# Four buffers and a new order in a SAGE stage, and two parts of the last layer in one block

### What is the reference?

```python
# layer 0: two SAGE convolutions (the second one is the stage that changes)
def _sage_conv(h, src, dst, Wl, bl, Wr, n_nodes):
    msg = h[src]
    agg = segment_sum(msg, dst, num_segments=n_nodes)
    deg = segment_sum(ones, dst, num_segments=n_nodes)
    agg = agg / maximum(deg, 1.0)[:, None]
    return agg @ Wl + bl + h @ Wr
h = relu(_sage_conv(x, src, dst, Wl1, bl1, Wr1, n))
h = relu(_sage_conv(h, src, dst, Wl2, bl2, Wr2, n))
# layer 3
e = (edge_feat @ We1 + be1) @ We2 + be2
msg = relu(e + node_feat[src])
pooled = segment_sum(msg, dst, num_segments=n)
# then (1 + eps) * node_feat + pooled through two linear layers with batch norm
```

### Which lines change?

In the SAGE stage the gather, own-row, residual and output buffers, and the edge product's input and output rows, go from two to four; the loop is unrolled by four, its lag goes from 6 to 8, and the operations of each engine stand in another order with other lags. In the last layer the two blocks become one: each engine runs the gather loop and then, without a meeting, the loop of the second part, which uses other PSUM banks and some of the tail's buffers. The sum is made in the buffer of the edge part, so that its next load waits for the store of the sum.

```diff
 class EdgeProduct:
-        self.rows = [kit.sb(f"ep_rows{b}", [T, G, self.A], F32, ctx) for b in range(2)]
+        self.rows = [kit.sb(f"ep_rows{b}", [T, G, self.A], F32, ctx) for b in range(ring)]
...
-            need(sp, self.turned, g - 1)
+            need(sp, self.turned, g + 1 - self.ring)
...
 def sage(kit, k, edge_attr, E):
-    LAG = 6
+    LAG = 8
+    RING = 4
...
-        XS, XD, XDT, AG, BASE, MIX, HR, XR, Y, OUT = (pair(n) for n in "XS XD XDT AG BASE MIX HR XR Y OUT".split())
+        XS, XD, XR, OUT = (bufs(n, RING) for n in "XS XD XR OUT".split())
+        XDT, AG, BASE, MIX, HR, Y = (bufs(n, 2) for n in "XDT AG BASE MIX HR Y".split())
...
-                    at, [(0, src_g.stage_ahead(pool, lambda g, h, b: [(s_turned, g - 1)], k.NG))]))
+                    at, [(0, src_g.stage_ahead(pool, lambda g, h, b: [(s_turned, g + 1 - RING)], k.NG))]), RING)
...
-                steps(sp, k.NG, LAG, lambda at: rounds(at, [(0, load), (0, edges.load(sp)), (3, load_x), (4, edges.store(sp)), (LAG, store)]))
+                steps(sp, k.NG, LAG, lambda at: rounds(at, [(0, load), (0, edges.load(sp)), (4, load_x), (5, edges.store(sp)), (LAG, store)]), RING)
...
                 steps(pe, k.NG, LAG, lambda at: rounds(at, [
-                    (2, turn_s), (1, turn_d), (2, edges.product(pe)), (3, mul_a), (1, edges.turn(pe)), (2, mul_b)]))
+                    (2, turn_d), (2, turn_s), (2, edges.turn(pe)), (3, mul_b), (3, mul_a), (3, edges.product(pe))]), RING)
...
                 steps(act, k.NG, LAG, lambda at: rounds(at, [
-                    (5, lambda g, h, b: ln.root(act, k.eps[:, 0:1], g, b)), (2, edges.take(act)), (1, edges.copy(act)),
-                    (2, copy_base), (1, copy_own), (3, relu),
-                    (5, scale)]))
+                    (4, copy_base), (7, lambda g, h, b: ln.root(act, k.eps[:, 0:1], g, b)), (2, copy_own),
+                    (4, edges.take(act)), (2, edges.copy(act)), (5, relu), (7, scale)]), RING)
...
                 steps(dve, k.NG, LAG, lambda at: rounds(at, [
-                    (2, total), (3, mix), (4, add_x), (5, lambda g, h, b: ln.invert(dve, g, b)), (4, measure)]))
+                    (4, mix), (2, total), (6, add_x), (7, lambda g, h, b: ln.invert(dve, g, b)), (6, measure)]), RING)
...
-def last_gather(kit, k, out):
+def last_layer(kit, k, out):
...
-        XS, EW, SUM = ([kit.sb(f"lg_{n}{b}", [T, W], F32, ctx) for b in range(RING)] for n in ("XS", "EW", "SUM"))
+        XS, EW = ([kit.sb(f"lg_{n}{b}", [T, W], F32, ctx) for b in range(RING)] for n in ("XS", "EW"))
...
+        XDT, MA, MB, Y = tail.XT, tail.MA, tail.MB, tail.Y
...
+        message_bank, own_bank, a_bank, b_bank, out_bank = B[4], B[5], B[6], B[7], B[0]
...
                 steps(pool, k.NG, LAG, lambda at: rounds(at, [
                     (1, src_g.fed_stage(pool, lambda g, h, b: [(added, g + 1 - RING)]))]), RING)
...
+                tail.finish(pool)
                 def put_rows(g, h, b):
...
+                def load_e(g, h, b):
+                    waits = [(stored[b], h * 16)] if not (isinstance(h, int) and h <= 0) else []
+                    kit.hold("sp", sp, *waits)
+                    sp.dma_start(tiles(EW[b]), edge_rows(k.edge_part, g, 0)).then_inc(e_in[b], 16)
+
+                def store(g, h, b):
+                    sp.wait_ge(added, g + 1)
+                    sp.dma_start(edge_rows(k.messages, g, 0), tiles(EW[b])).then_inc(stored[b], 16)
+
+                steps(sp, k.NG, LAG, lambda at: rounds(at, [
+                    (0, src_g.feed(sp)), (0, tail.load(sp)), (4, store), (LAG, tail.store(sp, out)), (1, load_e)]), RING)
                 def load_s(g, h, b):
                     need(sp, m_sum, g + 1 - RING)
-                    sp.dma_start(tiles(XS[b]), edge_rows(k.messages, g, 0)).then_inc(s_in[b], 16)
+                    kit.hold("sp", sp, (stored[b], (h + 1) * 16))
+                    sp.dma_start(tiles(SM[b]), edge_rows(k.messages, g, 0)).then_inc(s_in[b], 16)
...
             def _(pe):
+                steps(pe, k.NG, LAG, lambda at: rounds(at, [
+                    (2, tail.turn(pe)), (3, tail.project(pe)), (2, tail.hidden(pe))]), RING)
                 def message(g, h, b):
...
-        last_gather(kit, k, out)
-        kit.end_phase()
-        gin(kit, k, out)
+        last_layer(kit, k, out)
```

More of the change, by code:

```diff
@@ L144, in bn_moments @@
         for j in range(G):
-            last = nc.vector.bn_aggr(self.mv[b][:, j, :], self.stats[:, j, :])
+            last = nc.vector.bn_aggr(self.mv[b % 2][:, j, :], self.stats[:, j, :])
         last.then_inc(self.moments, 1)
@@ L166, in scale @@
         for j in range(G):
-            last = self.kit.nc.scalar.activation(out[:, j, :], x[:, j, :], ACT.Identity, bias=self.shift[b][:, j:j + 1],
-                                                 scale=self.rstd[b][:, j:j + 1])
+            last = self.kit.nc.scalar.activation(out[:, j, :], x[:, j, :], ACT.Identity, bias=self.shift[b % 2][:, j:j + 1],
+                                                 scale=self.rstd[b % 2][:, j:j + 1])
         last.then_inc(self.done, 1)
@@ L1410, with __init__ @@
 class EdgeProduct:
-    def __init__(self, kit, k, ctx, edge_attr, E, turn_bank, bank):
+    def __init__(self, kit, k, ctx, edge_attr, E, turn_bank, bank, ring):
         self.kit, self.k, self.nc, self.edge_attr, self.E = kit, k, kit.nc, edge_attr, E
@@ L1416, in __init__ @@
         self.full = k.NG - 1
-        self.rows = [kit.sb(f"ep_rows{b}", [T, G, self.A], F32, ctx) for b in range(2)]
+        self.ring = ring
+        self.rows = [kit.sb(f"ep_rows{b}", [T, G, self.A], F32, ctx) for b in range(ring)]
         self.last = kit.sb("ep_last", [T, G, self.A], F32, ctx)
         self.turned_rows = [kit.sb(f"ep_turned_rows{b}", [self.A, W], F32, ctx) for b in range(2)]
-        self.out = [kit.sb(f"ep_out{b}", [T, W], F32, ctx) for b in range(2)]
+        self.out = [kit.sb(f"ep_out{b}", [T, W], F32, ctx) for b in range(ring)]
         self.turn_bank, self.bank = turn_bank, bank
@@ L1423, in __init__ @@
             kit.sem(f"ep_{n}") for n in "clear last_in turned copied multiplied taken".split())
-        self.stored = [kit.sem(f"ep_stored{b}") for b in range(2)]
-        self.row_in = [kit.sem(f"ep_row_in{b}") for b in range(2)]
+        self.stored = [kit.sem(f"ep_stored{b}") for b in range(ring)]
+        self.row_in = [kit.sem(f"ep_row_in{b}") for b in range(ring)]
     def load(self, sp):
         def stage(g, h, b):
-            need(sp, self.turned, g - 1)
+            need(sp, self.turned, g + 1 - self.ring)
             if not (isinstance(g, int) and g == self.full):
@@ L1455, in finish @@
     def finish(self, sp):
-        for b in range(2):
-            sp.wait_ge(self.stored[b], 16 * ((self.k.NG - b + 1) // 2))
+        for b in range(self.ring):
+            sp.wait_ge(self.stored[b], 16 * ((self.k.NG - b + self.ring - 1) // self.ring))
     def turn(self, pe):
@@ L1486, in stage @@
             need(pe, self.taken, g)
-            multiply_rows(self.nc, self.bank, self.turned_rows[b], self.k.we[:, :], self.multiplied)
+            multiply_rows(self.nc, self.bank, self.turned_rows[b % 2], self.k.we[:, :], self.multiplied)
         return stage
@@ L1501, in sage, with bufs @@
     nc = kit.nc
-    LAG = 6
+    LAG = 8
+    RING = 4
     name = "s2"
     with ExitStack() as ctx:
-        def pair(n):
-            return [kit.sb(f"{name}_{n}{b}", [T, W], F32, ctx) for b in range(2)]
-        XS, XD, XDT, AG, BASE, MIX, HR, XR, Y, OUT = (pair(n) for n in "XS XD XDT AG BASE MIX HR XR Y OUT".split())
+        def bufs(n, count):
+            return [kit.sb(f"{name}_{n}{b}", [T, W], F32, ctx) for b in range(count)]
+        XS, XD, XR, OUT = (bufs(n, RING) for n in "XS XD XR OUT".split())
+        XDT, AG, BASE, MIX, HR, Y = (bufs(n, 2) for n in "XDT AG BASE MIX HR Y".split())
         ln = Norm(kit, ctx, f"{name}_ln")
         B = [ctx.enter_context(nc.psum_tensor(f"{name}_bank{i}", [T, 512], F32)) for i in range(6)]
-        edges = EdgeProduct(kit, k, ctx, edge_attr, E, B[4], B[5])
+        edges = EdgeProduct(kit, k, ctx, edge_attr, E, B[4], B[5], RING)
         src_g = Gather(kit, ctx, f"{name}_src", k.srcp_i, k.tab[0], XS)
@@ L1514, in sage @@
             "s_turned", "d_turned", "summed", "xdt", "a_mul", "b_mul", "base", "mixed", "hr", "added"))
-        own_in, x_in, stored = ([kit.sem(f"{name}_{n}{b}") for b in range(2)] for n in ("own_in", "x_in", "stored"))
+        own_in, x_in, stored = ([kit.sem(f"{name}_{n}{b}") for b in range(RING)] for n in ("own_in", "x_in", "stored"))
         with nc.Block() as block:
@@ L1526, in load @@
                 def load(g, h, b):
-                    need(sp, d_turned, g - 1)
+                    need(sp, d_turned, g + 1 - RING)
                     sp.dma_start(tiles(XD[b]), edge_rows(k.tab[0], g, k.N)).then_inc(own_in[b], 16)
                 def load_x(g, h, b):
-                    need(sp, added, g - 1)
```

(85 more changed lines are left out.)

16 lines of the change are left out of this document (8 added, 8 removed).

### What did one profiled run look like?

One profiled execution on the slowest core, in us unless ns is written; L12 is line 12 of the kernel. 1 busy time (PEld: TensorE's weight loads), 2 busy tenths in 40 slices (PEclk: granted clock), 3 DMA queues, 4 the chain that ended last, 5 costly groups with the idle time before them and its releaser, 6 DMA issues. The chain is left out here.

```text
span 2660.4 us, 61506 instructions
## 1 busy us (share of the span) xinstructions
PE 2141.8 (81%) x12452; PEld 1626.7 (61%) x12452; DVE 2026.8 (76%) x5260; ACT 1828.0 (69%) x6996; POOL 1644.8 (62%) x1705
## 2 busy tenths in 40 slices
PE   0599999999998688886999349979997878778883
PEld 0266666666666577774555238868886555556552
DVE  6779999999999576776999887859998333367672
ACT  0389999999999466675555115648988666667772
POOL 1177777777775565646777112358784777737776
PEclk9599999999999798987999659989999999989996
DMA  1067888888887677764555009977776888744441
GB/s 37 4 219 257 258 267 266 261 269 262 269 258 257 178 215 200 213 199 133 148 145 149 25 5 288 329 216 234 236 237 197 240 240 239 233 144 121 122 123 48
DMA packets 645094, 514.88 MB, mean 194 GB/s; under 512 B 88315, under 2 KB 529010, under 8 KB 644996
## 3 DMA queue, kind: packets, MB, share of 16 engines
q1 hardware_dynamic: 600658, 426.24, 51.3%
q0 software_dynamic: 43904, 87.26, 13.0%
q10 hardware_dynamic: 462, 0.60, 0.1%
HBM read 259.32 MB, written 256.90 MB: 194 GB/s over the span
## 5 line engine op out<-in xcount | busy, mean ns | idle before, releaser
L966 POOL DMA_INDIRECT dn_XD<-x,dn_ends x196 | 197.0, 1005 | 148.0 <-DMA x_own<-dn_XD 102.0
L2232 POOL DMA_INDIRECT out<-gi_OUT,gi_now x196 | 229.7, 1172 | 95.0 <-issue 50.6
L966 POOL DMA_INDIRECT dn_XS<-x,dn_ends x196 | 201.5, 1028 | 98.1 <-DMA dn_ends<-ends_i 51.6
L841 POOL DMA_INDIRECT lg_XS<-tab,lg_src_now x196 | 204.5, 1043 | 85.7 <-issue 58.2
L823 POOL DMA_INDIRECT s_XS<-tab,s_src_now x196 | 186.3, 950 | 110.1 <-PE s_bank L760 55.0
L1045 PE MATMUL dn_bank<-pair_mix,dn_YT 128*128 128x256 f32 x784 | 195.3, 392 | 60.2 <-DVE dn_YT L1150 60.2
L823 POOL DMA_INDIRECT gc_XS<-tab,gc_src_now x196 | 204.5, 1043 | 53.8 <-issue 45.3
L880 ACT ACTIVATE dn_sp_square<-dn_Y 128x128 f32<-128x128 f32 x784 | 230.5, 303 | 2.0 <-DVE dn_Y L1181 2.0
L823 POOL DMA_INDIRECT ga_XS<-tab,ga_src_now x196 | 186.1, 950 | 62.4 <-issue 58.7
L1045 PEld LDWEIGHTS dn_bank<-pair_mix,dn_YT 128*128 128x128 f32 x784 | 141.0, 190 | 98.2 <-DVE dn_YT L1150 82.9
L1700 PE MATMUL ga_bank<-w_cat,ga_DFT 128*128 128x396 f32 x392 | 156.4, 523 | 5.0 <-DVE ga_Z L1779 5.0
(11 more groups left out here) (411 smaller groups left out, 7611.9 us busy)
## 6 DMA issues: line engine op xcount, KB each, us to landing
dn_X<-x SPq DMA_DIRECT2D x98, 256.0 KB
tab<-dn_X1R SPq DMA_DIRECT2D x98, 256.0 KB
tab<-dn_H1R SPq DMA_DIRECT2D x98, 256.0 KB
tab<-dn_X2R SPq DMA_DIRECT2D x98, 256.0 KB
tab<-dn_X3R SPq DMA_DIRECT2D x98, 256.0 KB
x_own<-dn_XD SPq DMA_DIRECT2D x98, 128.0 KB
tab<-dn_HR SPq DMA_DIRECT2D x98, 128.0 KB
s_XD<-tab SPq DMA_DIRECT2D x49, 256.0 KB
```

Of the source, the lines that this page charges most:

```text
L841: pool.indirect_dma_start(self.bufs[b][:, j * T:(j + 1) * T], None, self.table, bass.IndirectOffsetOnAxis(ap=self.now[b][:, j:j + 1], axis ...
L966: pool.indirect_dma_start(buf[b][:, j * T:(j + 1) * T], None, x, bass.IndirectOffsetOnAxis(ap=ends[b][:, j, which:which + 1], axis=0)).the ...
L2232: pool.indirect_dma_start(out, bass.IndirectOffsetOnAxis(ap=now[b][:, j:j + 1], axis=0), OUT[b][:, j * T:(j + 1) * T], None, bounds_check= ...
```

### How long did it take before?

| | |
|---|---|
| median of three runs | 2663.08 us |
| the profiled execution's own time | 2662.1 us |
| its span in the profile | 2660.4 us |
| busy PE / DVE / ACT / POOL | 2141.8 / 2026.8 / 1828.0 / 1644.8 us |
| granted TensorE clock, mean | 0.926 of full |
| SAGE gathers (source line 823), first to last start | 876.7 to 1181.1 us |
| HBM read and written | 259.32 and 256.90 MB |

### Did it help?

Faster: a run takes 1.3% less time than it did.

The kernel takes 2628.66 us (2627.57 to 2630.13) beside 2662.77 us of the kernel before: a ratio of 0.9866, with an interval of 0.9843 to 0.9888, 34 us less. One execution of a kernel further down (two buffers in the new order) took 3713 us at a mean granted clock of 0.556, and that kernel's median is of its other five. The profiled execution took 2630.13 us, its span 2628.4 us against 2660.4 us.

What follows compares the result with a forecast made beforehand. The prediction took the loop around two gather buffers to set SAGE's period, then TensorE's work of about 5.5 us a group. It summed 2663 - 34 (SAGE) + 2 (lag) - 4 (last layer) = 2627 us, range 2608 to 2645.

Steps and rivals of the forecast that it cites:

- No engine is full: the loop around two buffers sets the period.: SAGE stage: engines wait for each other around two gather buffers, 6.2 us a group; four buffers and new lags remove most waits.
- The row with the granted clock of 0.85: SAGE stage before the change: TensorE busy 87 of 100 us, 5.5 us a group at a granted clock of 0.85.
- What is left is the larger of GpSimd's 5.1 us and TensorE's work, which stays at about 5.5 us unless its clock rises.: SAGE stage after the change: 5.5 us a group instead of 6.2, every engine near full.
- 34 us forecast: SAGE stage: 49 groups at 0.7 us less each, all of it on the path, 34 us saved.
- where 32 stood: SAGE stage: 34 us saved by shorter groups, with about 2 us given back by two more steps of lag.
- where 4 stood: Last layer: joining its two blocks into one saves 4 us.
- Two more steps of lag give back about 2 us.: SAGE stage: the longer lag costs about 2 us of the saving.
- One block removes only the 4.7 us between: Last layer: only the gap from the tail's last group (2333.6 us) to the first load (2338.3 us) goes, 4 us saved.
- makes a load wait for a store, three periods ahead of use, which costs nothing: Last layer: the in-place sum makes a load wait for a store, three periods ahead of use, at no cost.
- The way to a slower kernel that was named: SAGE stage: reordered TensorE runs at half clock in longer waits, about 7 us a group, 2700 us in all; slower 0.04.

### Why the total was met, and for another reason than the one given

The main cause of the gain is TensorE's clock in the SAGE stage, and the new order of its work brought it. A step is here the time from one group of rows to the next, by the start of TensorE's transpose of the group's own rows. Before, every SAGE step ended with a product whose result ScalarE had to copy out before it copied what TensorE's next turn needed; TensorE stood still for 0.80 us of most steps, and in 18 of 47 steps it then ran part of its work at 1.2 GHz instead of 2.4. Such a step took about 7.2 us instead of 5.6, 29.7 us in all. In the new order the copies go on beside other matmuls, the waits of a step are two short ones (0.52 and 0.20 us in one step of the timeline), and past the first nine steps, in which the pipeline fills, the clock stays at full: 47 steps took 265.8 us instead of 299.1. The second cause is the last layer, mainly its sum made in place.

How much each gave is known only roughly. In the profiles before and after, SAGE gave 27.4 us and the last layer 6.4 us; by the medians, with only the last layer changed the kernel took 2649.2 us, which leaves 14.0 us to the last layer and 20.5 us to SAGE.

Three kernels show the cause in SAGE. With SAGE in the new order and lags but only two buffers, the clock held once the pipeline was full and the kernel took 2635.1 us; with four buffers in the old order it took 2649.1 us, no less than with two buffers in the old order (2649.2 us; all three with the last layer in one block). And the old SAGE with three useless matmuls a step in the place of the wait took 2644.9 us instead of 2663.1: its clock was 1.00 from 1000 to 1100 us, and 2 slow steps were left of 18. The Trainium skill, "TensorE: Matmul & The Clock Gate", section "Part 1: The HAM clock gate", says that the slow clock is the default and that activity releases it; the trace agrees, as more work alone raised the clock from 0.85 to 1.00 in that stretch.

The prediction was 2627 us and the time 2628.66, but several of its steps missed:

- "No engine is full: the loop around two buffers sets the period." This is the step that failed. Two buffers did cost waits, and in the new order the profiles put 6 us on the two further ones, but the old order with four buffers kept its slow steps (15 of 47) and gained nothing that ten runs could show. The row with the granted clock of 0.85 was read only as a price of TensorE's work; that the full-clock steps took 5.6 us already, before any change, could have been read from the step lengths.
- "What is left is the larger of GpSimd's 5.1 us and TensorE's work, which stays at about 5.5 us unless its clock rises." The 5.5 us were a mean over both clocks: at the full clock TensorE was busy for 4.8 us of a step before, and steps of 4.54 us without a wait came up after. The clock did rise, and the 5.66 us of the mean step have another owner: a circuit in which VectorE's mix, scan, sum and shift are followed by ScalarE's scale and copy, and these by the next mix, 5.73 us. With the scale moved one step later the steps fell to 5.3 us and the kernel to 2607.2 us. That the size fitted (34 us forecast, 33.2 measured over the steps) was luck. By the medians the total fits for yet another reason: SAGE gave less than forecast, 20.5 us where 32 stood, and the last layer more, 14 us where 4 stood.
- "Two more steps of lag give back about 2 us." It was too small: 2.1 us were given back at the start of the stage and 3.7 us at its end. That the lag is the reason for both is likely, but it wasn't changed alone.
- "One block removes only the 4.7 us between", worth 4 us. The first load did come 3.6 us sooner behind the tail, but the fill then took 1.7 us longer, and the way from the last gather to the first put fell by only 1.2 us in that profile (36.56 to 35.33; 34.7 us with the last layer alone changed).
- The in-place sum "makes a load wait for a store, three periods ahead of use, which costs nothing". It even gained. With the two blocks kept apart and only the sum made in place, the gather loop of the last layer fell from 263.0 to 254.2 us, and the kernel took 2652.8 us beside 2665.2 us of the kernel before on the same chip. With the joined block the last layer alone is worth 14 us by the times (2649.2 beside 2663.1 us).
- The way to a slower kernel that was named, longer waits of TensorE at half clock in the new order, had the right quantity, and it went the other way.

Three things stay open. The rows don't show why one wait of 0.80 us a step lets the clock fall and waits of 0.52 and 0.20 us don't, though they add up to nearly as much; and the new order wasn't tried apart from its lags. Nor do they show why a gather takes less time when the sum is made in place; the in-place sum and the new place of its load in SyncE's order weren't tried apart. And what four buffers are worth in the old order lies between nothing (2649.1 beside 2649.2 us) and 10 us (SAGE took 322.1 us in the fastest run beside 332.1 us before).

### What carries over to other kernels?

Where several engines are each 60 to 90% busy, take the length of single steps and the granted clock of each before asking which engine limits: here steps of 5.6 us at a clock of 1.00 beside steps of 7.2 us at 0.76 showed that TensorE's clock fell, and an order with shorter waits was worth 27 us over 47 steps where two more buffers of each kind added 6 us. If filling the wait with useless matmuls makes the kernel faster, as it did here by 18 us, the clock is the cause. When a new order has removed that, look for the circuit of operations that starts again as soon as it ends, and move one of its members a step later; here that was ScalarE's final scale, worth 21.5 us.

### What did the runs show that was not expected?

147 matmuls that nothing reads, 41.0 us of busy time, made the kernel 18 us faster. In a balanced stage, moving one operation by one step was worth 21.5 us by the medians (2628.7 to 2607.2), about as much as all that SAGE's new order and buffers gave (20.5 us, 2649.2 to 2628.7). And the same gather instruction took 1043 ns on the mean in the kernel before and 999 ns with only the sum in place, its median unchanged at 944 ns.
